# A selective-scan kernel: the softplus correction on VectorE, three summed terms and an h without a spare column

## The chip, the cores and the metric

The kernel runs on one core of a Trainium2 chip. The metric is the time of one execution on the device in microseconds; before the change the median of three runs is 37,437.1 us (37,436.43 to 37,439.46). TensorE multiplies matrices, VectorE (DVE in the rows) does the scans, ScalarE (ACT) the functions, GpSimd (POOL) products, and SyncE (SP) issues the DMAs.

## The reference

Four Mamba-like layers follow one another on x of 8 x 64 x 64 x 96 in float32. Each normalises in groups, projects to 192 inner channels and a gate, convolves, runs selective scans over the 4096 positions, normalises, gates, projects back and is added to x. Layers 0 and 2 scan in four directions, layer 1 too with every other row reversed, layer 3 in one. The core of each:

```python
delta = jax.nn.softplus(dts + dt_proj_b[None, :, :, None])
def step(h, inp):
    u_t, d_t, b_t, c_t = inp
    dA = jnp.exp(d_t[..., None] * A[None])
    h = dA * h + (d_t * u_t)[..., None] * b_t[:, :, None, :]
    y = jnp.einsum('bkdn,bkn->bkd', h, c_t)
    return (h, y)
```

There are 16 states n for each channel. In the kernel softplus is relu(v) + log(1 + exp(-|v|)), and a correction for what 1 + exp(-|v|) loses by rounding.

## The kernel before

Each layer has an expand stage, a scan stage (`scan_stage`) and a merge stage. The change is in the scan stage. It works on chunks of 1024 positions (CH). A chunk has 3 tiles of 128 rows (channels of a pair of batches), and a tile 16 steps, n = 0 to 15. A body of the loop holds two chunks: one read forward and one read backward in time (in the last layer both forward), so 6 tiles and 96 steps s. Two steps make a pair v, of which there are 48 in a body; `h` is a ring of 4 buffers, one for a pair, each 128 x 2 x 1025.

For each step:

- ScalarE makes `decay` = exp(delta x A) (`decay_of`, L1101), two steps ahead.
- TensorE fills the PSUM buffer `slot` with B spread over the rows (`fill_b`, L898); in the code it stands two steps ahead, and it waits until the scan two steps before has freed the slot. VectorE multiplies it by delta x u (L1036).
- VectorE scans (L1062) into `h[:, :, 1:]`. In every third pair (v % 3 == 2, `on_pool`) GpSimd makes the product instead (`made`, L1283), ScalarE writes the decay into `slot`, and the scan is that of L1058. These steps need neither fill nor multiply.
- Once a pair is scanned, ScalarE saves both last columns as the next chunk's state (`save`, L1109, column CH), and GpSimd gates: it multiplies by C from columns 1.. into columns 0..CH-1 (`gate`, L1262). The last column is not overwritten, so the gate waits for the scans alone.
- TensorE reduces the gated pair into `psy` (`reduce`, L968), in its code at the odd step of the second pair after. A scan of pair v waits for the reduction of pair v - 4, and for the save of it.

Beside this each tile prepares the delta of the next. At set steps n: TensorE projects (n = 0, 1: L916), ScalarE takes relu and the absolute value (2, L1124, L1125), exp and 1 + exp (3, L1130, L1132), the logarithm (4, L1138) and the correction (1 + exp) - 1 (5, L1144). TensorE sums four terms in `psc` (L935: relu, log, minus excess, plus exp, two halves each) at n = 4 to 7, and at n = 8 ScalarE copies the sum to `delta` (L1155). Each engine works through its instructions in the order in which they are written; the waits are on semaphores. The step constants stand at the top: `SUM_AT` gives the step n of each half term, `CORRECTION_AT` is 5. The functions follow.

## Time and profile before

| | |
|---|---|
| median of three runs | 37,437.1 us |
| the profiled execution's own time | 37,436.43 us |
| its span, first to last instruction | 37,434.6 us |
| VectorE busy | 33,867.2 us, 90% |
| GpSimd busy | 31,107.2 us, 83% |
| TensorE busy | 27,489.6 us, 73% |
| ScalarE busy | 19,017.1 us, 51% |
| mean granted TensorE clock | 0.814 |

The profile is of one execution. An engine's busy time leaves out its waits and its register and semaphore instructions. The share is a mean over stages of different kinds; four long stretches, one for each layer, are the scan stages. TensorE's clock is granted at full rate (1.00) or at half (0.50).

### The profile page before, as it was taken

Reading aid. Unit: us, or ns where it says so; the run is one execution under the profiler, and the core shown is the slowest. Engines: PE = TensorE matmul, PEld = TensorE weight load, DVE = VectorE, ACT = ScalarE, POOL = GpSimd, SP = SyncE. Lnnn points to the kernel's source line nnn. Section 1 sums busy time; section 2 is a strip of 40 time slices with the busy share of each in tenths; the row PEclk is TensorE's granted clock in tenths of the full one; section 3 lists DMA queues with packets and bytes.
Section 4 is the critical chain, followed back from the end, with each engine's and each line's share of the span. In section 5 each row is a group of like instructions: output and inputs, shape, how many; then the busy total and the mean of one; then the engine's idle time right before and its main releaser. Section 6 shows DMA issues by size and latency. Waiting matters only on the chain. (4 is left out here: it accounts for less than half of the span.)

```text
span 37434.6 us, 335995 instructions
## 1 busy us (share of the span) xinstructions
PE 27489.6 (73%) x77616; PEld 7503.9 (20%) x77616; DVE 33867.2 (90%) x18423; ACT 19017.1 (51%) x23286; POOL 31107.2 (83%) x7776
## 2 busy tenths in 40 slices
PE   5777777777766777777777766777777777766777
PEld 2111111111122111111111112111111111112114
DVE  6999999999977999999999977999999999976993
ACT  4555555555534555555555534555555555534551
POOL 1999999999962999999999962999999999974994
PEclk7888888888878888888888878888888888877886
DMA  4666666666675666666666675666666666675665
GB/s 152 165 165 168 165 164 166 164 163 165 165 232 174 165 164 165 163 165 164 165 163 163 164 227 174 165 164 163 166 164 166 163 165 165 164 230 184 165 163 176
DMA packets 2388306, 6376.98 MB, mean 170 GB/s; under 512 B 691536, under 2 KB 836304, under 8 KB 2376400
## 3 DMA queue, kind: packets, MB, share of 16 engines
q1 hardware_dynamic: 2386640, 6362.76, 63.4%
q14 instruction: 1595, 13.07, 0.1%
q8 instruction: 71, 1.16, 0.0%
HBM read 2961.86 MB, written 764.47 MB: 100 GB/s over the span
## 5 line engine op out<-in xcount | busy, mean ns | idle before, releaser
L1262 POOL TENSOR_TENSOR h<-h,c 128x2048 f32<-128x2048 f32 x4992 | 20800.0, 4176 | 2260.4 <-DVE h L1062 1988.6
L1062 DVE TENSOR_TENSOR_SCAN h<-decay,state,slot 128x1024 f32<-128x1024 f32 x6656 | 15625.1, 2348 | 814.5 <-ACT state L1206 33.2
L968 PE MATMUL psy<-h,t_fold 128*32 128x512 f32 x40000 | 11515.0, 746 | 0.0
L898 PE MATMUL slot<-bc,pick 96*128 96x512 bf16 x13328 | 4969.0, 466 | 7855.6 <-DVE h L1058 4802.3
L1036 DVE TENSOR_TENSOR slot<-du,slot 128x1024 f32<-128x1024 f32 x6656 | 8048.1, 1209 | 675.1 <-PE slot L898 569.1
L1101 ACT ACTIVATE decay<-delta,na 128x1024 f32<-128x1024 f32 x6664 | 7570.4, 1145 | 1817.4 <-DVE h L1062 1640.1
L1283 POOL TENSOR_TENSOR made<-du,b 128x2048 f32<-128x2048 f32 x1664 | 7531.6, 4526 | 151.3 <-DMA b<-bcdram 121.9
L1058 DVE TENSOR_TENSOR_SCAN h<-slot,state,made 128x1024 f32<-128x1024 f32 x3328 | 7609.3, 2327 | 4.6 <-ACT slot L1101 4.5
L1101 ACT ACTIVATE slot<-delta,na 128x1024 f32<-128x1024 f32 x3328 | 3716.7, 1117 | 6373.7 <-DVE h L1062 6367.5
L968 PEld LDWEIGHTS psy<-h,t_fold 128*32 128x32 f32 x40000 | 2165.1, 127 | 7917.9 <-issue 7576.5
L898 PEld LDWEIGHTS slot<-bc,pick 96*128 96x128 bf16 x13328 | 868.5, 104 | 13935.0 <-DVE h L1058 7655.2
L1275 POOL TENSOR_TENSOR du<-delta,u 128x1024 f32<-128x1024 f32 x628 | 1478.4, 2354 | 2352.8 <-ACT delta L1155 2352.8
L1109 ACT COPY state<-h 128x2 f32<-128x2 f32 x4992 | 925.7, 185 | 3961.3 <-DVE h L1062 2839.7
L916 PE MATMUL psc<-dts,wdt 32*128 32x512 f32 x2512 | 2171.5, 974 | 0.9 <-ACT dts L1189 0.9
L1653 POOL TENSOR_TENSOR ya<-ya,yb 128x1024 f32<-128x1024 f32 x360 | 999.9, 2786 | 858.8 <-DMA ub<-useq 792.5
L906 PE MATMUL psc<-u,wx 128*96 128x512 f32 x2544 | 1530.5, 705 | 0.4 <-DMA bdt<-in_bdt 0.3
L1597 DVE SCALAR_TENSOR_TENSOR total<-ub,dsum,ya 128x1024 f32<-128x1024 f32 x240 | 474.2, 1982 | 901.1 <-DMA ub<-useq 519.2
L935 PE MATMUL psc<-log,t_ident 128*128 128x512 f32 x2512 | 1220.5, 608 | 51.0 <-ACT log L1138 46.9
L1124 ACT ACTIVATE relu<-psc,bdt 128x1024 f32<-128x1024 f32 x628 | 694.9, 1107 | 1053.7 <-PE psc L916 1053.7
L935 PE MATMUL psc<-relu,t_ident 128*128 128x512 f32 x2512 | 1214.4, 606 | 9.2 <-ACT ex L1125 9.2
L935 PE MATMUL psc<-excess,t_less 128*128 128x512 f32 x2512 | 1203.2, 601 | 0.0
L935 PE MATMUL psc<-ex,t_ident 128*128 128x512 f32 x2512 | 1181.5, 592 | 0.0
(111 smaller groups left out, 18699.7 us busy)
## 6 DMA issues: line engine op xcount, KB each, us to landing
delta<-delta SPq DMA_DIRECT2D x10048, 128.0 KB, 2.6
du<-du SPq DMA_DIRECT2D x10048, 128.0 KB, 2.7
c<-bcdram SPq DMA_DIRECT2D x6720, 128.0 KB, 2.8
b<-bcdram SPq DMA_DIRECT2D x6688, 128.0 KB, 3.0
u<-useq SPq DMA_DIRECT2D x212, 1536.0 KB, 6.6
yseq<-ybuf SPq DMA_DIRECT2D x624, 512.0 KB, 2.9
ya<-yseq SPq DMA_DIRECT2D x420, 512.0 KB, 4.3
yb<-yseq SPq DMA_DIRECT2D x360, 512.0 KB, 5.3
```

Of the source, the lines that this page charges most:

```text
L898: mm = pe.matmul(slot[s % 2][:, cols], pick[:, rows_of, :], bc[q % 2][:, cols], start=True, stop=True)
L906: mm = pe.matmul(psc[0:96, HALF[a]], wx[q][:, s, :], u[q][:, s, HALF[a]], start=(s == 0), stop=(s == TILES - 1))
L916: pe.matmul(psc[:, HALF[a]], wdt[q][:, t, :], dts[q][:, HALF[a]], start=True, stop=True)\
L935: mm = pe.matmul(psc[:, HALF[a]], T["less" if term == 2 else "ident"][:, :], (relu, log, excess, ex)[term][:, HALF[a]], start=(term == 0), ...
L968: mm = pe.matmul(psy[rows, cols], T["fold"][:, :], h[v % H_RING][:, c, cols], start=(v % QUADS == 0), stop=(v % QUADS == QUADS - 1), skip_ ...
L1036: dve.tensor_tensor(slot[s % 2][:], du4[j % DU_RING][:, s % 2, :], slot[s % 2][:], ALU.mult)\
L1058: dve.tensor_tensor_scan(out, slot[s % 2][:, order], made[p % MADE_RING][:, s % 2, order], first, ALU.mult, ALU.add).then_inc(sem["h_ready ...
L1062: dve.tensor_tensor_scan(out, decay[s % DECAY_RING][:, order], slot[s % 2][:, order], first, ALU.mult, ALU.add).then_inc(sem["h_ready"], 1)
L1101: act.activation(dst[:], delta4[j % DELTA_RING][:, s % 2, :], ACT.Exp, scale=na[q][:, k:k + 1])\
L1262: pool.tensor_tensor(both[:, :, 0:CH], both[:, :, 1:], c4[g][:, order].unsqueeze(1).broadcast_to((P, 2, CH)), ALU.mult)\
L1275: pool.tensor_tensor(du[:], delta[:], u[q][:, t, :], ALU.mult).then_inc(sem["du_ready"], 1)
L1283: pool.tensor_tensor(made[k % MADE_RING][:], du4[j % DU_RING][:], b4[k % B_RING][:].unsqueeze(1).broadcast_to((P, 2, CH)), ALU.mult)\
```

## The change

Four edits, of which the first two belong together:

- The correction is now one instruction of VectorE: ScalarE writes 1 + exp into `psc` (PSUM) and VectorE computes excess = (psc - 1) - exp, at n = 5 between the multiply and the scan. ScalarE's `correction` goes.
- TensorE sums three terms and not four (the term `ex` is now within `excess`). Their six halves stand at n = 6, 6, 6, 7, 7, 7. Before, the eight halves stood at 4, 4, 5, 5, 6, 6, 7, 7.
- `h` has 1024 columns. The scan writes in the order of the positions (backwards in a backward chunk), so neither the gate nor the copy of `psy` reverses anything, and the gate writes where it reads. As it overwrites the last column, it waits for ScalarE's save of the state; the scan's own wait for the save goes.
- The table `minus_one` goes.

```diff
-SUM_AT = (4, 4, 5, 5, 6, 6, 7, 7)
+SUM_AT = (6, 6, 6, 7, 7, 7)
...
-        h = ring("h", H_RING, (P, 2, CH + 1))
+        h = ring("h", H_RING, (P, 2, CH))
...
                     if term == 0 and a == 0:
                         pe.wait_ge(sem["relu_ready"], A + 1)
-                        pe.wait_ge(sem["abs_ready"], A + 1)
+                        pe.wait_ge(sem["excess_ready"], A + 1)
...
-                    if term == 2 and a == 0:
-                        pe.wait_ge(sem["excess_ready"], A + 1)
-                    if term == 3 and a == 0:
-                        pe.wait_ge(sem["exp_ready"], A + 1)
                     mm = pe.matmul(psc[:, HALF[a]], T["less" if term == 2 else "ident"][:, :],
-                                   (relu, log, excess, ex)[term][:, HALF[a]], start=(term == 0), stop=(term == 3),
-                                   skip_group_check=True)
+                                   (relu, log, excess)[term][:, HALF[a]], start=(term == 0), stop=(term == 2))
...
                         dve.wait_ge(sem["reduced"], C0 * UNITS + (v + 1 + REDUCE_LAG))
-
-                        dve.wait_ge(sem["state_saved"], C0 * UNITS + (v + 1))
...
-                    out = h[v % H_RING][:, s % 2, 1:]
+                    out = h[v % H_RING][:, s % 2, order]
...
+                def correction(A):
+                    dve.wait_ge(sem["one_plus_ready"], A + 1)
+                    dve.scalar_tensor_tensor(out=excess[:], in0=psc[:], scalar=1.0, in1=ex[:], op0=ALU.subtract,
+                                             op1=ALU.subtract).then_inc(sem["excess_ready"], 1)
...
+                            if n == CORRECTION_AT:
+                                correction(C0 * TILES + after)
                             scan(C0, body, s, g)
...
-                    act.activation(excess[:], ex[:], ACT.Identity, bias=1.0)\
+                    act.activation(psc[:], ex[:], ACT.Identity, bias=1.0)\
...
-                def correction(A):
-                    act.wait_ge(sem["one_plus_ready"], A + 1)
-                    act.activation(excess[:], excess[:], ACT.Identity, bias=T["minus_one"][:, 0:1])\
-                        .then_inc(sem["excess_ready"], 1)
...
-                    act.copy(ybuf[:], psy[:, order]).then_inc(sem["y_copied"], 1)
+                    act.copy(ybuf[:], psy[:]).then_inc(sem["y_copied"], 1)
...
-                    pool.wait_ge(sem["h_ready"], C0 * STEPS + (2 * v + 2 + H_START))
+                    pool.wait_ge(sem["state_saved"], C0 * UNITS + (v + 2))
...
-                    pool.tensor_tensor(both[:, :, 0:CH], both[:, :, 1:],
-                                       c4[g][:, order].unsqueeze(1).broadcast_to((P, 2, CH)), ALU.mult)\
+                    pool.tensor_tensor(both[:], both[:], c4[g][:].unsqueeze(1).broadcast_to((P, 2, CH)), ALU.mult)\
                         .then_inc(sem["gated"], 1)
```

TensorE in the body's second tile, from the fills of steps 4 and 5 (`slot`) to the reduction of step 7 (`psy`), before; x2 is the two halves, a row without it one half:

```order
L898 MATMUL slot_1<-bc_1,pick 128x512 x2
L898 MATMUL slot_1<-bc_1,pick 128x512 x2
L968 MATMUL psy<-h_1,t_fold 32x512 x4
L935 MATMUL psc<-relu,t_ident 128x512 x2
L935 MATMUL psc<-log,t_ident 128x512 x2
L968 MATMUL psy<-h_1,t_fold 32x512 x4
L898 MATMUL slot_1<-bc_1,pick 128x512 x2
L935 MATMUL psc<-excess,t_less 128x512 x2
L898 MATMUL slot_1<-bc_1,pick 128x512 x2
L935 MATMUL psc<-ex,t_ident 128x512 x2
L968 MATMUL psy<-h_1,t_fold 32x512 x4
```

And after, from the same two fills:

```order
L896 MATMUL slot_1<-bc_1,pick 128x512 x2
L896 MATMUL slot_1<-bc_1,pick 128x512 x2
L961 MATMUL psy<-h_1,t_fold 32x512 x4
L961 MATMUL psy<-h_1,t_fold 32x512 x4
L896 MATMUL slot_1<-bc_1,pick 128x512 x2
L929 MATMUL psc<-relu,t_ident 128x512 x2
L929 MATMUL psc<-log,t_ident 128x512
L896 MATMUL slot_1<-bc_1,pick 128x512 x2
L929 MATMUL psc<-log,t_ident 128x512
L929 MATMUL psc<-excess,t_less 128x512 x2
L961 MATMUL psy<-h_1,t_fold 32x512 x4
L896 MATMUL slot_1<-bc_1,pick 128x512 x2
```

In this tile steps 6 and 7 are a GpSimd pair, so steps 4 and 5 hold no fill. Before, the relu and log terms stood between the two reductions; now the reductions follow each other, and relu, log and excess stand behind the fill of step 8, with the fill of step 9 between the halves of log. The last reduction of both pieces is step 7's.

VectorE in the same tile, steps 4 and 5 and the first scan of the GpSimd pair, before (a scan is named like a scalar_tensor_tensor here):

```order
L1036 TENSOR_TENSOR slot_0<-du_0_0,slot_0 128x1024
L1062 SCALAR_TENSOR_TENSOR h_0<-decay_0,state,slot_0 128x1024
L1036 TENSOR_TENSOR slot_0<-du_0_0,slot_0 128x1024
L1062 SCALAR_TENSOR_TENSOR h_0<-decay_0,state,slot_0 128x1024
L1058 SCALAR_TENSOR_TENSOR h_0<-slot_0,state,made_0 128x1024
```

And after:

```order
L1029 TENSOR_TENSOR slot_0<-du_0_0,slot_0 128x1024
L1053 SCALAR_TENSOR_TENSOR h_0<-decay_0,state,slot_0 128x1024
L1029 TENSOR_TENSOR slot_0<-du_0_0,slot_0 128x1024
L1060 SCALAR_TENSOR_TENSOR excess<-psc,ex 128x1024
L1053 SCALAR_TENSOR_TENSOR h_0<-decay_0,state,slot_0 128x1024
L1049 SCALAR_TENSOR_TENSOR h_0<-slot_0,state,made_0 128x1024
```

The correction stands between the multiply and the scan of step 5; nothing else moves on VectorE.

## Rows read from the trace of the kernel before

**Rows 1.** The page, part 1: busy time, share of the span, instructions.
```profile
PE 27489.6 (73%) x77616; PEld 7503.9 (20%) x77616; DVE 33867.2 (90%) x18423; ACT 19017.1 (51%) x23286; POOL 31107.2 (83%) x7776
```
**Rows 2.** Windows: the first scan stage, and all four summed.
```profile
core 0: us, PE busy (x) PEld busy (x) DVE busy (x) ACT busy (x) POOL busy (x), PEclk, DMA share, GB/s
800.30:10582.80 9782.50, 7387.83 (x21238) 1850.78 (x21238) 9418.86 (x5119) 5298.54 (x6597) 9101.67 (x2238) 0.83 0.64 164
...
sum 31855.80, PE 24094.55 PEld 6036.50 DVE 30611.22 ACT 17227.16 POOL 29577.40; mean PE 6023.64 PEld 1509.13 DVE 7652.81 ACT 4306.79 POOL 7394.35
```
**Rows 3.** Groups by line: out<-in, shapes, count | busy us, mean ns | idle before.
```profile
L1262 POOL TENSOR_TENSOR h<-h,c 128x2048 f32<-128x2048 f32 x4992 | 20800.0, 4176 | 2260.4 <-DVE h L1062 1988.6 <-DVE h L1058 271.7
...
L1062 DVE TENSOR_TENSOR_SCAN h<-decay,state,slot 128x1024 f32<-128x1024 f32 x6656 | 15625.1, 2348 | 814.5 <-ACT state L1206 33.2
...
L1036 DVE TENSOR_TENSOR slot<-du,slot 128x1024 f32<-128x1024 f32 x6656 | 8048.1, 1209 | 675.1 <-PE slot L898 569.1 <-issue 103.0
...
L1058 DVE TENSOR_TENSOR_SCAN h<-slot,state,made 128x1024 f32<-128x1024 f32 x3328 | 7609.3, 2327 | 4.6 <-ACT slot L1101 4.5
...
L1283 POOL TENSOR_TENSOR made<-du,b 128x2048 f32<-128x2048 f32 x1664 | 7531.6, 4526 | 151.3 <-DMA b<-bcdram 121.9 <-DMA du<-du 24.6
...
L1275 POOL TENSOR_TENSOR du<-delta,u 128x1024 f32<-128x1024 f32 x628 | 1478.4, 2354 | 2352.8 <-ACT delta L1155 2352.8
```
**Rows 4.** Timeline, VectorE, second tile of a body: start, duration, [wait before].
```profile
1323.84 1.23 DVE L1036 TENSOR_TENSOR slot<-du,slot 128x1024 f32<-128x1024 f32 x1 [1.00 <-PE slot L898]
...
1325.20 2.35 DVE L1062 TENSOR_TENSOR_SCAN h<-decay,state,slot 128x1024 f32<-128x1024 f32 x1
...
1327.46 1.21 DVE L1036 TENSOR_TENSOR slot<-du,slot 128x1024 f32<-128x1024 f32 x1
...
1328.78 2.35 DVE L1062 TENSOR_TENSOR_SCAN h<-decay,state,slot 128x1024 f32<-128x1024 f32 x1
...
1331.04 4.56 DVE L1058 TENSOR_TENSOR_SCAN h<-slot,state,made 128x1024 f32<-128x1024 f32 x2
...
1342.70 1.21 DVE L1036 TENSOR_TENSOR slot<-du,slot 128x1024 f32<-128x1024 f32 x1
```
**Rows 5.** Groups by line: scalar_tensor_tensor of VectorE in the other stages.
```profile
L1597 DVE SCALAR_TENSOR_TENSOR total<-ub,dsum,ya 128x1024 f32<-128x1024 f32 x240 | 474.2, 1982 | 901.1 <-DMA ub<-useq 519.2 <-POOL ya L1653 381.8
...
L547 DVE SCALAR_TENSOR_TENSOR acc<-xp,convw,ps_t 128x1024 f32<-128x1024 f32 x144 | 183.6, 1275 | 224.1 <-PE ps_t L351 207.3 <-ACT ready L459 16.8
```
**Rows 6.** Timeline, TensorE, the same tile.
```profile
1319.21 3.63 PE L968 MATMUL psy<-h,t_fold 128*32 128x512 f32 x8
...
1324.31 1.91 PE L968 MATMUL psy<-h,t_fold 128*32 128x512 f32 x8
...
1330.27 1.91 PE L968 MATMUL psy<-h,t_fold 128*32 128x512 f32 x8
...
1333.42 0.61 PE L898 MATMUL slot<-bc,pick 96*128 96x512 bf16 x2 [1.24 <-DVE h L1058]
```
**Rows 7.** Windows just before the same tile and in its first steps.
```profile
1310.00:1313.70 3.70, 0.46 (x3) 0.11 (x2) 3.70 (x3) 2.49 (x4) 2.48 (x2) 1.00 0.32 71
...
1313.70:1323.90 10.20, 10.20 (x19) 2.11 (x18) 8.96 (x6) 6.70 (x8) 9.89 (x3) 0.50 0.64 158
```
**Rows 8.** Timeline, TensorE: the sum of the first tile, ahead of the loop.
```profile
750.60 3.61 PE L935 MATMUL psc<-relu,t_ident 128*128 128x512 f32 x4 [2.30 <-ACT ex L1125]
...
754.04 1.88 PE L935 MATMUL psc<-log,t_ident 128*128 128x512 f32 x4
...
755.76 1.88 PE L935 MATMUL psc<-excess,t_less 128*128 128x512 f32 x4
```
**Rows 9.** Timeline, all engines, steps 2 to 4 of a tile: scans, gate, save.
```profile
5031.37 4.57 DVE L1058 TENSOR_TENSOR_SCAN h<-slot,state,made 128x1024 f32<-128x1024 f32 x2
...
5036.01 4.18 POOL L1262 TENSOR_TENSOR h<-h,c 128x2048 f32<-128x2048 f32 x1 [0.31 <-DVE h L1058]
...
5038.75 0.18 ACT L1109 COPY state<-h 128x2 f32<-128x2 f32 x1
```

More of the change, by code:

```diff
@@ L927, in add_up @@
                         pe.wait_ge(sem["relu_ready"], A + 1)
-                        pe.wait_ge(sem["abs_ready"], A + 1)
+                        pe.wait_ge(sem["excess_ready"], A + 1)
                     if term == 1 and a == 0:
                         pe.wait_ge(sem["log_ready"], A + 1)
-                    if term == 2 and a == 0:
-                        pe.wait_ge(sem["excess_ready"], A + 1)
-                    if term == 3 and a == 0:
-                        pe.wait_ge(sem["exp_ready"], A + 1)
                     mm = pe.matmul(psc[:, HALF[a]], T["less" if term == 2 else "ident"][:, :],
-                                   (relu, log, excess, ex)[term][:, HALF[a]], start=(term == 0), stop=(term == 3),
-                                   skip_group_check=True)
-                    if term == 3 and a == HALVES - 1:
+                                   (relu, log, excess)[term][:, HALF[a]], start=(term == 0), stop=(term == 2))
+                    if term == 2 and a == HALVES - 1:
                         mm.then_inc(sem["summed"], 1)
@@ L983, in _ @@
                     project_delta(0, 0, 0, a)
-                for term in range(4):
+                for term in range(3):
                     for a in range(HALVES):
@@ L1068, in _ @@
                     dve.memset(h[j][:], 0.0).then_inc(sem["zeroed"], 1)
+                correction(0)
                 per_g = (2 if both_ways else 1) * NCH // BODY_CHUNKS
@@ L1077, in _ @@
                                 multiply(C0, body, s)
+                            after = s // NS + 1
+                            if n == CORRECTION_AT:
+                                correction(C0 * TILES + after)
                             scan(C0, body, s, g)
@@ L1108, in save @@
                     q = v // UNITS
-                    act.copy(state[:, q if both_ways else 0, k:k + 2], h[v % H_RING][:, :, CH])\
+                    act.copy(state[:, q if both_ways else 0, k:k + 2], h[v % H_RING][:, :, 0 if backward(q) else CH - 1])\
                         .then_inc(sem["state_saved"], 1)
@@ L1192, in _ @@
                 logarithm(0)
-                correction(0)
                 take_delta(0, 0)
@@ L1232, in _ @@
                                 logarithm(C0 * TILES + after)
-                            if n == CORRECTION_AT:
-                                correction(C0 * TILES + after)
                             if (t, n) == HI_AT:
@@ L1245, in _ @@
                         save(C0, BU - 1)
-                copy_y(NC, 0, BODY_CHUNKS - 1)
+                copy_y(NC, 0)
             @block.gpsimd
```

15 lines of the change are left out of this document (6 added, 9 removed).

## The prediction

> **What bounds the kernel now.** I read the page's busy shares first [rows 1]: VectorE 90% and GpSimd 83% of the span. Then the busy time in the first scan stage [rows 2]: VectorE is busy 9,418.9 of 9,782.5 us (96%), GpSimd 93%, TensorE 76%. All four scan stages together are 31,855.8 of the 37,434.6 us, and the change touches nothing that takes time outside them, so the case is decided there. The groups by line [rows 3] say what VectorE does: two kinds of scan of 2.35 and 2.33 us and the multiply of 1.21 us, 6656 + 3328 + 6656 of them, 31.3 ms in all. Its idle time is small: 814.5 us before the scans of L1062, which is mostly the short gap between a multiply and the scan that waits for it, and 675.1 us before the multiplies, 569.1 of it put down to TensorE's fill of `slot`. The timeline of one tile [rows 4] shows both: 1327.46 to 1328.78 is a multiply's start to its scan's start, 1.32 us; the step's other part, scan start to the next start, is 2.26 us (1328.78 to 1331.04); and the multiply at 1323.84 stands behind 1.00 us of waiting for a fill. So VectorE sets the time, and anything added in its queue counts in full unless it falls into such a wait.
>
> A body of the loop has 6 tiles of 16 steps; 32 of its 96 steps take their product from GpSimd. Two thirds of 96 steps at 3.58 us and one third at 2.28 us (4.56 / 2 in [rows 4]) are 302 us; 32 bodies of the first stage take 9,782.5 / 32 = 305.7 us each. That difference, 3.6 us a body, is all that VectorE loses to others now. There are 104 bodies and 624 tiles in the loops, and 4 more tiles before them.
>
> **Edit 1, the correction moves from ScalarE to VectorE.** It stands once per tile, between the multiply and the scan of step 5. The operation has one input in PSUM and one in SBUF and no row before. Nearest is L547, also a scalar_tensor_tensor of 1024 with one input in PSUM: 1275 ns [rows 5]. From below, the multiply L1036 with 1209 ns; from above, L1597 with 1982 ns, whose two inputs are both in SBUF while GpSimd works beside it. I take 1275: L1036 runs at 1209 beside a GpSimd that is 93% busy, so one SBUF input costs nothing there.
> The Trainium skill (GPSIMD Engine Reference, section 1, Specifications) says that GpSimd contends with VectorE instructions that have two SBUF inputs; the trace agrees as far as L1597's mean against L547's goes, and by it the new operation, with one, stays at the low price.
> Path cost: VectorE starts the next instruction some 0.09 us before the last one's 2.35 us are over (2.26 against 2.35, [rows 4]). Between a multiply and its scan the new instruction takes the place of the wait: 1.12 to its start and 1.19 to the scan's, 2.31 against 1.32, so +0.99 us. In 2 tiles of 6 step 5 belongs to a GpSimd pair, where no multiply stands, and it costs 1.19. Mean 1.06 x 624 = 660 us; bounds 0.93 x 624 = 580 (at 1209) and, at 1982, 1.76 x 624 = 1,100. Its wait on ScalarE's 1 + exp should cost nothing, since that is written two loop steps earlier; behind the waiting instruction stand the scan of step 5 and so everything. ScalarE loses one pass a tile, which is off the path.
>
> **Edit 2, three terms summed and not four, all at steps 6 and 7.** TensorE loses the `ex` term, but steps 4 and 5 are now without sums and 6 and 7 hold one and a half terms each. The order above shows it for the second tile of a body, whose steps 6 and 7 are a GpSimd pair: no fill stands in steps 4 and 5, so TensorE is left with two reductions. Today the relu and log terms fill the time between the reductions at 1324.31 and 1330.27 [rows 6]. After, the two reductions of 1.91 end near 1328.1 and TensorE waits until the fill at 1333.42, now 1.0 us later: about 6 us idle. Such a gap lowers the clock: with 0.46 us busy in the 3.7 us from 1310.0 the granted clock is 1.00, and in the next 10.2 us, with TensorE busy throughout, it is 0.50 [rows 7]; a reduction takes 3.63 us there and 1.91 otherwise [rows 6], and the two halves of a term 3.61 against 1.88 [rows 8].
> The Trainium skill (TensorE: Matmul & The Clock Gate, Part 1) has the half rate as the default state, which activity releases; that fits these rows, and speaks against thinning steps 4 and 5.
> What it costs: counted from the fill of step 8 (start 1333.42), TensorE must get through two fills, three terms, a reduction and the fill of step 10 before the multiply of step 10 (1342.70), 9.28 us. Start to start at full clock a term is 1.72 (754.04 to 755.76, [rows 8]), a reduction 1.74, a fill 0.45 and the last one 0.6 to its end: 0.9 + 5.2 + 1.7 + 0.6 = 8.4, in time by 0.9. Each microsecond at half clock adds half a microsecond. The half-clock stretches of the rows last 3.4 us from the sum's start (750.60 to 754.04, [rows 8]) and 10.2 us [rows 7]: 8.4 + 1.7 or 8.4 + 5.1 us of the 9.28, a stall of 0.8 to 4.2 us. I take 5.2 us at half clock, nearer to the stretch in which sums ran: 8.4 + 2.6 - 9.28 = 1.7 us. It applies to 2 tiles of 6. In 2 others steps 8 and 9 are the pair; the sums start after step 5's reduction, 9.7 us of work for 11.7 us (two steps of 3.58, two of 2.28): 0 to 3.1, I take 0.6. In the last 2, steps 10 and 11 are the pair, no fill is due, but ScalarE's copy of the sum stands ahead of its decay of step 10: 0 to 1.5, I take 0.4. Per body 2 x 2.7 = 5.4 us, x 104 = 560 us; bounds 0 and 2 x 8.8 x 104 = 1,830.
>
> **Edit 3, h without its spare column, and gated in place.** GpSimd now waits for ScalarE's save of the state and not for the scan. That save comes late where ScalarE is in the softplus work or a decay: in [rows 9] two scans end at 5035.94, their gate starts at 5036.01 and their save only at 5038.75, 2.7 us later. Behind that gate wait GpSimd's next product (`made`), which a pair some two pairs on scans from, and TensorE's reduction, which frees h for the scans four pairs on. GpSimd's work per body is 48 x 4.18 + 16 x 4.53 + 6 x 2.35 = 287 us [rows 3] of 305.7, and a reduction stands more than a pair's scans behind its gate; both take in a delay of 3 us. I price it at 0. Also one wait leaves every even scan. From multiply to scan it is 1.36 us in an even step and 1.32 in an odd one (1323.84 to 1325.20, 1327.46 to 1328.78, [rows 4]), and an even step has two waits more; 0.03 us on 4,992 scans is 150 us at most, 0 at least. The longer one comes in two thirds of the pairs and only in part from this wait: I take -50. The reversed views change no stream length: 0, bounds 0 and 0.
>
> **Sum.** 660 + 560 - 50 = +1,170 us on the profiled execution's 37,436.4 us, which stands 0.7 us below the median of the three runs: 38,610 us, 3.1% slower.
>
> **The rivals.**
> B, the clock holds or TensorE's slack covers the bunching: only the new VectorE instruction counts. 37,436 + 660 - 50 = 38,050. For it: TensorE has less work, and VectorE gives it 1 us at step 5. Against: the 6 us gap.
> C, each bunch runs at half clock to its end, as the 10.2 us stretch did: 37,436 + 660 + 1,830 - 50 = 39,880. Against: these sums use all 128 rows and columns and the short stretch of [rows 8] ended during the first of them.
> D, GpSimd becomes the bound. The gate takes 4,176 ns with its output one element off its input, made takes 4,526 with everything aligned [rows 3]. If the aligned gate costs the latter, GpSimd has 64 x 4.53 + 14 = 304 us a body, and a wait for a save of 1.35 us (half of the 2.7 above) in each of 16 rounds of three gates brings 325.6 against 305.7: +20 x 104 = +2,070, 39,500. Against: GpSimd waits for saves only when it is ahead.
> The Trainium skill (GPSIMD Engine Reference, section 3.1) gives 4497 ns for a two-input operation over 2048 elements; made's row is near it, the gate's below; by that figure D's load would be the same within 2 us a body.
> E, the other side: the new instruction only fills waits. VectorE's 569.1 us of waiting for fills goes, since TensorE has one term less, and the operation costs its lower bound: 37,436 + 580 - 569 - 50 = 37,397, no change. It decides only if the wait at step 4 [rows 4] disappears. Against: that wait comes from steps 0 and 1, before the sums, which are not changed.
>
> **How the numbers follow.** Forecast 47%, B 25%, C 15%, D 10%, E 3%. 0.2%, 75 us, is about what a measurement can tell from no change. A, B, C and D are all slower: 96% with a little of E; same 3%; faster 1%. Range: from B's lower side (580 and -150: 37,870), rounded to 37,900, up to 39,600, which takes in D and leaves out most of C.
>
> **What would show it.** VectorE's busy time up by about 800 us, with a group of 628 near 1.28 us; a wait of 1 to 3 us for fills before step 10 of the second and fifth tile, TensorE's clock at half in step 6; the old wait before step 4 still there; gates at 4.18 us. Wrong if the new instruction is over 1.5 us or waits for ScalarE, if fill waits total as before (B), if gates near 4.5 us and scans wait for `made` or for reductions (D).

## The result, and the profile after

The changed kernel takes 38,453.8 us (median of four runs, 38,447.9 to 38,469.7) against 37,438.3 for the kernel before beside it: a ratio of 1.027, with an interval of 1.0253 to 1.0286. The forecast was 38,610 with a range of 37,900 to 39,600. The profiled execution of after takes 38,402.8 us, 966 more than before's 37,436.4, and the working below is on these two.

The page of after, the busy line that answers to [rows 1]:

```profile
PE 27194.9 (71%) x75104; PEld 7272.2 (19%) x75104; DVE 34558.5 (90%) x19050; ACT 18333.0 (48%) x22658; POOL 32818.9 (85%) x7776
```

VectorE is busy 691.3 us longer. TensorE is busy 295 us less although more of it runs at half clock: the mean granted clock is 0.775 against 0.814. The windows of the scan stages show where the time went; the first stage and the sum of the four, to be held against [rows 2]:

```profile
806.70:10880.50 10073.80, 7320.09 (x20470) 1784.71 (x20470) 9632.39 (x5311) 5090.42 (x6405) 9631.07 (x2238) 0.78 0.65 160
...
sum 32819.60, PE 23810.95 PEld 5808.56 DVE 31306.24 ACT 16546.79 POOL 31291.75; mean PE 5952.74 PEld 1452.14 DVE 7826.56 ACT 4136.70 POOL 7822.94
```

The scan stages are 963.8 us longer, so all of the loss is there. The groups by line of after (busy us, mean ns, then the idle time ahead of the group and what ended it), against [rows 3]:

```profile
L1252 POOL TENSOR_TENSOR h<-h,c 128x2048 f32<-128x2048 f32 x4992 | 22507.8, 4525 | 1236.6 <-ACT state L1111 1234.2
...
L1053 DVE TENSOR_TENSOR_SCAN h<-decay,state,slot 128x1024 f32<-128x1024 f32 x6656 | 15615.8, 2346 | 717.5 <-ACT state L1199 38.3 <-issue 30.4 <-PE psy L961 1.6
...
L1029 DVE TENSOR_TENSOR slot<-du,slot 128x1024 f32<-128x1024 f32 x6656 | 8050.2, 1209 | 968.7 <-PE slot L896 897.5 <-issue 39.3 <-DMA du<-du 26.6
...
L1060 DVE SCALAR_TENSOR_TENSOR excess<-psc,ex 128x1024 f32<-128x1024 f32 x628 | 758.6, 1208 | 62.4 <-ACT psc L1134 62.4
```

Four readings. The new instruction takes 1208 ns and waits for ScalarE only 62.4 us in all, over four times. The multiplies' idle time rises from 675.1 to 968.7, the part put down to fills from 569.1 to 897.5. (Of before's 569.1 us, 249 stand before the first multiply of a body and 321 before step 4 of the second, third, fifth and sixth tile; the first of these places has 200 us in after, so the rise is in the others.) The idle time before L1053 falls from 814.5 to 717.5. And the gate takes 4525 ns where it took 4176. On VectorE the balance is 691.3 busy + 293.6 + 62.4 + 13.7 (before L1049) - 97.0 = 964 of the 966 us.

The timeline of the second tile of a body, on VectorE and TensorE, from the reduction of step 5 to the multiply of step 10 (start, duration, the wait ahead in brackets). The last five rows are of the third tile: the multiply of step 4, the fill for step 7 and the reduction of step 5 behind it, and the fill and the multiply of step 10:

```profile
1503.84 1.91 PE L961 MATMUL psy<-h,t_fold 128*32 128x512 f32 x8 [1.28 <-ACT ybuf L1172]
1504.67 1.22 DVE L1060 SCALAR_TENSOR_TENSOR excess<-psc,ex 128x1024 f32<-128x1024 f32 x1
1505.80 2.34 DVE L1053 TENSOR_TENSOR_SCAN h<-decay,state,slot 128x1024 f32<-128x1024 f32 x1
1508.05 4.57 DVE L1049 TENSOR_TENSOR_SCAN h<-slot,state,made 128x1024 f32<-128x1024 f32 x2
...
1510.43 1.04 PE L896 MATMUL slot<-bc,pick 96*128 96x512 bf16 x2 [4.68 <-DVE h L1049]
1511.26 3.62 PE L929 MATMUL psc<-relu,t_ident 128*128 128x512 f32 x4
...
1514.67 1.62 PE L929 MATMUL psc<-log,t_ident 128*128 128x512 f32 x2
...
1516.76 1.23 DVE L1029 TENSOR_TENSOR slot<-du,slot 128x1024 f32<-128x1024 f32 x1 [0.57 <-PE slot L896]
1517.42 1.88 PE L929 MATMUL psc<-excess,t_less 128*128 128x512 f32 x4
...
1521.07 1.04 PE L896 MATMUL slot<-bc,pick 96*128 96x512 bf16 x4
1521.72 1.23 DVE L1029 TENSOR_TENSOR slot<-du,slot 128x1024 f32<-128x1024 f32 x1 [1.28 <-PE slot L896]
...
1553.52 1.23 DVE L1029 TENSOR_TENSOR slot<-du,slot 128x1024 f32<-128x1024 f32 x1 [1.29 <-PE slot L896]
...
1561.76 1.03 PE L896 MATMUL slot<-bc,pick 96*128 96x512 bf16 x2 [3.89 <-DVE h L1053]
1562.72 3.63 PE L961 MATMUL psy<-h,t_fold 128*32 128x512 f32 x8
...
1573.84 1.04 PE L896 MATMUL slot<-bc,pick 96*128 96x512 bf16 x4
1574.48 1.23 DVE L1029 TENSOR_TENSOR slot<-du,slot 128x1024 f32<-128x1024 f32 x1 [1.16 <-PE slot L896]
```

TensorE ends the reduction at 1505.75, waits 4.68 us for the pair's first scan, and then its fill and the relu term run slowly: 3.62 us for a term that takes 1.88 at full clock. The multiplies of steps 9 and 10 wait 0.57 and 1.28 us. In the third tile the idle stretch is one of 3.89 us, the fill behind it takes 1.03 and the reduction of step 5 itself 3.63 us, and the fill of step 10 is late by 1.16. The windows over these stretches of the second tile (third column from the end: the granted clock):

```profile
1505.80:1510.40 4.60, 0.00 (x0) 0.00 (x0) 4.60 (x4) 2.23 (x3) 3.38 (x2) 0.85 0.60 199
1510.40:1513.90 3.50, 3.47 (x6) 1.56 (x7) 3.40 (x3) 2.40 (x4) 3.50 (x1) 0.50 0.21 62
1514.60:1521.70 7.10, 7.10 (x22) 2.41 (x21) 5.16 (x3) 2.36 (x4) 5.15 (x2) 0.91 0.51 158
```

TensorE does nothing for 4.6 us and the clock falls within them, the next 3.5 us run at 0.50 (the lower level, 1.2 GHz), and it comes back during the bunch.

The same, worked out over all 104 bodies: the mean time from the start of one scan to the start of the next, us, for the scans of steps 4 and 10 in the tiles in which a multiply stands there (counted up to the scan named; an undisturbed step is 3.58), and the mean of a body. The columns on the right are experiments told below.

```
                  before  after    e1    e12    e11    e14
step 4,  tile 2    4.42    4.19   4.34   4.26   4.16   4.09
step 4,  tile 3    4.43    4.50   4.70   4.70   4.47   3.60
step 4,  tile 5    4.50    3.61   4.34   4.40   3.66   3.81
step 4,  tile 6    4.43    3.63   4.13   4.15   3.75   3.59
step 10, tile 2    3.60    4.79   4.89   4.91   4.80   3.57
step 10, tile 3    3.58    4.90   4.89   4.89   4.92   4.92
step 10, tile 5    3.60    4.77   4.72   4.72   4.76   3.58
step 10, tile 6    3.58    4.85   4.98   4.96   4.82   4.17
a body           306.41  315.68 318.16 318.18 315.65 311.02
```

After against before, a body: the new instruction, 0.93 us in tiles 2, 3, 5 and 6 and 1.05 to 1.07 in tiles 1 and 4, +5.84; step 10, with the 0.55 and 0.12 us of step 9 in tiles 2 and 5, +5.61; step 4, -1.85; step 1 of tile 5, +0.21; many even scans a little earlier, -0.54. Together 9.27 us, 964 us over 104 bodies.

### The profile page after: what moved, and what is told of

Its sections match the earlier page's. It is cut to its first block and busy times, and to the rows that moved or that the text cites. A ratio compares the mean times of both kernels' runs of the same rounds, so it can differ in the third digit from the quotient of the medians.

```text
span 38401.1 us, 329722 instructions
## 1 busy us (share of the span) xinstructions
PE 27194.9 (71%) x75104; PEld 7272.2 (19%) x75104; DVE 34558.5 (90%) x19050; ACT 18333.0 (48%) x22658; POOL 32818.9 (85%) x7776
## 5 line engine op out<-in xcount | busy, mean ns | idle before, releaser
L1252 POOL TENSOR_TENSOR h<-h,c 128x2048 f32<-128x2048 f32 x4992 | 22507.8, 4525 | 1236.6 <-ACT state L1111 1234.2
L1053 DVE TENSOR_TENSOR_SCAN h<-decay,state,slot 128x1024 f32<-128x1024 f32 x6656 | 15615.8, 2346 | 717.5 <-ACT state L1199 38.3
L961 PE MATMUL psy<-h,t_fold 128*32 128x512 f32 x40000 | 12158.1, 783 | 265.7 <-ACT ybuf L1172 265.7
L896 PE MATMUL slot<-bc,pick 96*128 96x512 bf16 x13328 | 5068.1, 477 | 8872.2 <-DVE h L1049 5586.0
L1029 DVE TENSOR_TENSOR slot<-du,slot 128x1024 f32<-128x1024 f32 x6656 | 8050.2, 1209 | 968.7 <-PE slot L896 897.5
L1049 DVE TENSOR_TENSOR_SCAN h<-slot,state,made 128x1024 f32<-128x1024 f32 x3328 | 7625.9, 2326 | 18.3 <-ACT slot L1103 18.3
L914 PE MATMUL psc<-dts,wdt 32*128 32x512 f32 x2512 | 1922.7, 870 | 0.9 <-ACT dts L1183 0.9
L929 PE MATMUL psc<-relu,t_ident 128*128 128x512 f32 x2512 | 1670.1, 800 | 22.8 <-DVE excess L1060 22.8
L1150 ACT COPY delta<-psc 128x1024 f32<-128x1024 f32 x628 | 635.0, 1011 | 2005.3 <-PE psc L929 2005.3
L904 PE MATMUL psc<-u,wx 128*96 128x512 f32 x2544 | 1457.5, 672 | 18.3 <-DMA bdt<-in_bdt 17.0
L929 PE MATMUL psc<-log,t_ident 128*128 128x512 f32 x2512 | 1327.5, 624 | 0.0
```

The lines of the kernel that those rows point to most:

```text
L896: mm = pe.matmul(slot[s % 2][:, cols], pick[:, rows_of, :], bc[q % 2][:, cols], start=True, stop=True)
L904: mm = pe.matmul(psc[0:96, HALF[a]], wx[q][:, s, :], u[q][:, s, HALF[a]], start=(s == 0), stop=(s == TILES - 1))
L914: pe.matmul(psc[:, HALF[a]], wdt[q][:, t, :], dts[q][:, HALF[a]], start=True, stop=True)\
L929: mm = pe.matmul(psc[:, HALF[a]], T["less" if term == 2 else "ident"][:, :], (relu, log, excess)[term][:, HALF[a]], start=(term == 0), sto ...
L961: mm = pe.matmul(psy[rows, cols], T["fold"][:, :], h[v % H_RING][:, c, cols], start=(v % QUADS == 0), stop=(v % QUADS == QUADS - 1), skip_ ...
L1029: dve.tensor_tensor(slot[s % 2][:], du4[j % DU_RING][:, s % 2, :], slot[s % 2][:], ALU.mult)\
```

## The experiments

Medians in us with the lowest and highest run, the ratio to the kernel before beside it with its interval, and the waits of VectorE's multiplies put down to TensorE's fills (before 569.1, after 897.5):

| | median | ratio | fill waits |
|---|---|---|---|
| e1, edits 1 and 2 only | 38,665.4 (38,654 to 38,689) | 1.0326 [1.0309, 1.0344] | 1075.0 |
| e2, edit 3 only | 37,588.8 (37,564 to 37,601) | 1.0038 [1.0024, 1.0053] | 669.1 |
| e3, after without the instruction | 37,748.3 (37,721 to 37,778) | 1.0078 [1.0062, 1.0095] | 793.9 |
| e4, sums from step 5 | 38,037.0 (38,029 to 38,040) | 1.0158 [1.0141, 1.0175] | 506.5 |
| e6, both inputs in SBUF | 39,707.4 (39,702 to 39,713) | 1.0608 [1.0590, 1.0626] | 986.2 |
| e7, fill ahead of reduction | 38,431.3 (38,427 to 38,454) | 1.0269 [1.0251, 1.0286] | 428.8 |
| e8, before with four spare columns | 37,444.2 (37,417 to 37,486) | 1.0005 [0.9995, 1.0014] | 569.3 |
| e10, e1 with four spare columns | 38,626.6 (38,620 to 38,639) | 1.0319 [1.0301, 1.0336] | 1055.2 |
| e11, e12 without the scan's wait | 38,395.6 (38,380 to 38,417) | 1.0256 [1.0239, 1.0273] | 896.2 |
| e12, e1 with gates after saves | 38,666.5 (38,656 to 38,671) | 1.0328 [1.0311, 1.0345] | 1075.1 |
| e13, before with zero passes | 37,431.2 (37,426 to 37,465) | 0.9999 [0.9989, 1.0008] | 485.4 |
| e14, reductions repeated | 37,940.8 (37,931 to 37,949) | 1.0135 [1.0118, 1.0152] | 467.7 |

**e3: the instruction alone.** After, with VectorE's instruction left out: `excess` is filled with zeros once, and TensorE's sums wait for ScalarE's 1 + exp in its place.

```diff
-                            if n == CORRECTION_AT:
-                                correction(C0 * TILES + after)
```

> The kernel after without the correction's VectorE instruction; excess is zero, so the output lacks the rounding correction. TensorE sums the same three terms at steps 6 and 7 and waits for 1 + exp. My theory: the instruction's 5.9 us a body (620 us) go, the waits before step 10 stay (about 900 us before the multiplies in all): 37,750 to 37,950. Rival, the instruction alone makes the loss and the sums' place costs nothing: 37,400 to 37,500. Second rival, removing it also closes the gap before step 6 and with it the clock's fall: waits before the multiplies fall by 300 us or more, 37,500 to 37,700.

It is 705 us below after by the medians and 625 between the two profiled executions; the instruction's direct cost is 5.84 x 104 = 607 us of that. The waits hardly move in sum: without the instruction the multiplies wait 103.6 us less for fills (897.5 to 793.9) but 158.0 us more for `du` (26.6 to 184.6), 1003.9 us in all against 968.7. So the instruction fills next to no waits: rival E has nothing for it. What is left, 302 us over its own before (37,446.0), is edits 2 and 3.

**e4: where the sums stand.** One table in after.

```diff
-SUM_AT = (6, 6, 6, 7, 7, 7)
+SUM_AT = (5, 5, 6, 6, 7, 7)
```

> The kernel after with one table changed: the six half terms at steps 5, 5, 6, 6, 7, 7 and not 6, 6, 6, 7, 7, 7. VectorE's instruction is the same. My theory (bunched sums at half clock make TensorE late for step 10): the clock is up when step 6 comes, the waits before the multiplies fall from 897 us to 300 to 600, time 38,050 to 38,250. Rival, TensorE's lateness comes from elsewhere (the reductions, the gates) and the sums' place has no part: 38,400 to 38,500.

The three terms are the same work in both; moving three of the six halves one step ahead gives back 417 us, and the fill waits go to 506.5, under those of before. In tiles 2 and 5 step 10 takes 3.58 and 3.57 us again; in tiles 3 and 6 it still takes 4.72 and 4.40. That shows that the place of the sums costs it, but not yet whether by the clock or by the pile of work.

**e14: the gap filled with work.** After, with the reduction of step 5 done three times over in the second and fifth tile: TensorE gets more work, in the idle stretch and nowhere else. The output is not the reference's.

```diff
+                    for again in range(2 if v in (TILE_UNITS, 4 * TILE_UNITS) else 0):
+                        for cols in HALF:
+                            for c in range(2):
+                                rows = slice(first + GROUP * c, first + GROUP * c + GROUP)
+                                mm = pe.matmul(psy[rows, cols], T["fold"][:, :], h[v % H_RING][:, c, cols],
+                                               start=False, stop=False, skip_group_check=True)
```

> The kernel after, where in the second and fifth tile of each body the reduction that stands in step 5 is done three times over (its output then is not the reference's); the sums' place is unchanged. It fills the idle time of TensorE before step 6 with 3.8 us of the same work. Theory, the clock: it is at full rate when the sums of these two tiles start, and their waits before step 10 (1.7 and 1.3 us a body) fall to under 0.4 us: 38,150 to 38,300. Rival, the bunch is late by its amount of work whatever the clock: unchanged or more, 38,450 to 38,600.

The timeline of the same tile in e14, TensorE and the multiply of step 10:

```profile
1498.42 3.63 PE L968 MATMUL psy<-h,t_fold 128*32 128x512 f32 x16
...
1503.67 0.61 PE L896 MATMUL slot<-bc,pick 96*128 96x512 bf16 x2 [1.62 <-DVE h L1055]
1504.12 1.88 PE L929 MATMUL psc<-relu,t_ident 128*128 128x512 f32 x4
...
1512.93 1.21 DVE L1035 TENSOR_TENSOR slot<-du,slot 128x1024 f32<-128x1024 f32 x1
```

Its windows over the idle stretch that was, and over the relu term:

```profile
1497.60:1503.60 6.00, 4.46 (x22) 1.26 (x18) 6.00 (x5) 3.12 (x4) 4.27 (x2) 1.00 0.69 200
1503.60:1507.00 3.40, 3.33 (x10) 1.53 (x11) 3.38 (x3) 2.31 (x4) 3.40 (x1) 1.00 0.12 28
```

With 755 us more of reductions the kernel is 513 us faster, and all of TensorE's work together takes only 50 us more than in after (27,244.8 against 27,194.9), since the rest of it runs faster. The clock stays at 1.00, the relu term takes 1.88 us and not 3.62, and the multiply of step 10 has no wait. The bunch behind is the same in both, so by itself it costs nothing in these tiles; the gap ahead of it does, by the clock. Step 10 of tile 3, where no work was added, keeps its wait (4.92).

The gain is more than I expected (38,150 to 38,300), because it does not end in these two tiles. Steps 9 and 10 of tiles 2 and 5 give 3.1 us a body, 321 us. The rest is mostly step 4 of tile 3 (4.50 to 3.60) and step 10 of tile 6 (4.85 to 4.17). At the first of these the clock is up as well: over the bodies its mean in steps 0 to 2 of tile 3 is 0.81, 0.86 and 0.78, against 0.55, 0.54 and 0.53 in after. How the added work of tile 2 leads to that, and what changed in tile 6, no run separates. The groups of e14 with the repeated reductions and the multiplies:

```profile
L968 PE MATMUL psy<-h,t_fold 128*32 128x512 f32 x3328 | 755.1, 592 | 0.0
...
L1035 DVE TENSOR_TENSOR slot<-du,slot 128x1024 f32<-128x1024 f32 x6656 | 8045.7, 1209 | 535.3 <-PE slot L896 467.7 <-DMA du<-du 54.3 <-issue 10.1
```

Between the two profiled executions lie 472 us; 430 of them are fill waits (897.5 to 467.7).

**e1 and e2: the parts apart.** e1 is after with edit 3 undone, e2 is before with edit 3 alone.

```diff
 e2 on before:
-        h = ring("h", H_RING, (P, 2, CH + 1))
+        h = ring("h", H_RING, (P, 2, CH))
-                        dve.wait_ge(sem["state_saved"], C0 * UNITS + (v + 1))
-                    pool.wait_ge(sem["h_ready"], C0 * STEPS + (2 * v + 2 + H_START))
+                    pool.wait_ge(sem["state_saved"], C0 * UNITS + (v + 2))
```

> The kernel after with edit 3 undone: h has its spare column again, the gate waits for the scans and writes one element lower, the scan waits for the save. Edits 1 and 2 stay. My theory (the loss is the VectorE instruction and TensorE's lateness before step 10; GpSimd is never the limit): gates back at 4.18 us, time within 100 us of the kernel after (38,454), rather above it by up to 70 us for the scan's extra wait: 38,400 to 38,550. Rival, GpSimd's slower gates (4.53 us) and their wait for the save are part of the loss: several hundred us faster than the kernel after, 37,900 to 38,200.

> The kernel before with edit 3 alone: h of 1024 columns, gate in place, gate waits for the save. My theory: gates at 4.53 us, no wait of VectorE changes, a gain of 0 to 100 us from the scan's lost wait: 37,340 to 37,440. Rival, GpSimd is part of the loss: 37,600 to 38,000, with scans or multiplies that wait longer.

Edit 3 alone costs 143 us, and beside edits 1 and 2 it gains 211 (38,453.8 against 38,665.4). Neither theory had that. The groups of e2:

```profile
L1060 DVE TENSOR_TENSOR_SCAN h<-decay,state,slot 128x1024 f32<-128x1024 f32 x6656 | 15621.9, 2347 | 732.3 <-ACT state L1203 23.7 <-DVE slot L1036 16.0 <-issue 4.0
...
L1036 DVE TENSOR_TENSOR slot<-du,slot 128x1024 f32<-128x1024 f32 x6656 | 8051.2, 1210 | 853.1 <-PE slot L898 669.1 <-DMA du<-du 180.7
```

The scans' idle time shrinks as expected (814.5 to 732.3), but the multiplies wait 178 us longer: 100.0 us more for fills, and 180.7 us for `du` from a DMA in place of the 103.0 us that the row of before puts down to "issue". Some 104 of the 180.7 stand before the first multiply of a body, where before has a wait of the same length under the other name; 77 are new. By scan starts the loss is in three places of a body: step 13 of tiles 1 and 4 (+1.08 and +0.80 us, fills) and step 0 of tile 4 (+0.88, `du`). Against it step 4 is shorter by 1.17 us in the four tiles together. Its timeline at step 13 of tile 1 and, the last row, at step 0 of tile 4:

```profile
1757.86 4.57 DVE L1056 TENSOR_TENSOR_SCAN h<-slot,state,made 128x1024 f32<-128x1024 f32 x2
...
1759.99 2.34 POOL L1270 TENSOR_TENSOR du<-delta,u 128x1024 f32<-128x1024 f32 x1
...
1763.01 3.73 PE L906 MATMUL psc<-u,wx 128*96 128x512 f32 x4 [2.15 <-DMA bdt<-in_bdt]
...
1766.53 1.06 PE L898 MATMUL slot<-bc,pick 96*128 96x512 bf16 x2
...
1767.63 1.23 DVE L1036 TENSOR_TENSOR slot<-du,slot 128x1024 f32<-128x1024 f32 x1 [1.62 <-PE slot L898]
...
1878.43 1.23 DVE L1036 TENSOR_TENSOR slot<-du,slot 128x1024 f32<-128x1024 f32 x1 [1.16 <-DMA du<-du]
```

The same place in before:

```profile
1749.05 2.39 POOL L1275 TENSOR_TENSOR du<-delta,u 128x1024 f32<-128x1024 f32 x1
...
1750.51 4.57 DVE L1058 TENSOR_TENSOR_SCAN h<-slot,state,made 128x1024 f32<-128x1024 f32 x2
...
1753.34 2.92 PE L906 MATMUL psc<-u,wx 128*96 128x512 f32 x4
```

GpSimd's `du` starts 2.13 us after the pair's scans in e2 and 1.46 us ahead of them in before. TensorE's projection of `u` starts 5.15 us after the scans and not 2.83, behind a wait for a DMA, and takes 3.73 us where it took 2.92, and the fill behind it is late; in tile 4 the spread copy of `du` itself is late. The load waited for (`bdt`, issued by SyncE) stands in SyncE's program behind waits for gates and for `du`: it is issued at 1755.44 in e2, 2.42 us ahead of the pair's scans, and at 1744.90 in before, 5.61 us ahead. So the delay of GpSimd most likely has a price after all, by way of the DMA queue, though GpSimd is nowhere the bound.

**e8 and e10: the gate's duration.** Before (e8) and e1 (e10) with four spare columns, so that the gate's output lies 16 bytes from its input and not 4.

```diff
-        h = ring("h", H_RING, (P, 2, CH + 1))
+        h = ring("h", H_RING, (P, 2, CH + 4))
-                    pool.tensor_tensor(both[:, :, 0:CH], both[:, :, 1:],
+                    pool.tensor_tensor(both[:, :, 0:CH], both[:, :, 4:],
```

> The kernel before with four spare columns of h and not one: the scan writes from column 4 and the gate from columns 4.. to 0.., so that input and output lie 16 bytes apart; nothing waits otherwise. If the alignment of the gate's operands sets its time, gates take 4.5 us as in the kernel with edit 3 alone, and VectorE waits for the du copies as there; the time then is 37,500 to 37,620 if the gate's duration is what edit 3 alone cost, and 37,440 to 37,480 if it was the wait for the save. Rival, writing to the very place that is read makes the gate slow: gates at 4.18 us and 37,440.

> Edits 1 and 2 with four spare columns of h: gates wait for the scans alone, as in the kernel with one spare column (38,665), and differ from it in their duration alone if alignment sets it. Theory: later and longer gates spread TensorE's reductions, which keeps its clock and is why the kernel after (38,454) beats the one-column kernel; then with gates of 4.5 us this one comes to 38,400 to 38,550. Rival, the late start behind the save or the scan's lost wait makes that difference: 38,620 to 38,700.

The gate of e8:

```profile
L1262 POOL TENSOR_TENSOR h<-h,c 128x2048 f32<-128x2048 f32 x4992 | 22511.9, 4531 | 597.7 <-DVE h L1062 595.0
```

So working in place is not what makes the gate slow: 16 bytes apart it takes 4.53 us too. What makes it 4.18 us with one spare column is the offset of 4 bytes or the length of a row of `h` (1025 elements against 1028 and 1024); the two change together here. Alone the slower gate costs nothing (1.0005, and GpSimd's waits shrink from 2260.4 to 597.7 in its place), and e10 is within 39 us of e1, so my theory for it, that longer gates are why after beats e1, fell. e2's loss needs something besides the slower gate: the gate's wait for the save, the scan's lost wait or the order in which the scan writes. The timelines speak for the first; none of them was tried alone on before.

**e12 and e11: the two waits of edit 3, one at a time, on e1.** In e12 the gate waits for the save; in e11 the scan's own wait for it goes as well.

```diff
 e12 on e1:
-                    pool.wait_ge(sem["h_ready"], C0 * STEPS + (2 * v + 2 + H_START))
+                    pool.wait_ge(sem["state_saved"], C0 * UNITS + (v + 1 + H_RING))
 e11 on e12:
-                        dve.wait_ge(sem["state_saved"], C0 * UNITS + (v + 1))
```

> Edits 1 and 2 with h's spare column (38,665) and the gate waiting for the save, as in the kernel after; the scan's own wait for the save is kept. The kernel after is 211 us faster than the one-column kernel. If the gate's late start is what does it: 38,450 to 38,530. Rival, the scan's lost wait does it: 38,640 to 38,700.

> The same, and the scan's wait for the save taken out: the waits are now those of the kernel after, and only the spare column, the gate's 4.18 us and the reversed reads differ. If waits alone make the 211 us: 38,430 to 38,480. The lost wait by itself is worth 0.03 us on each even scan that follows a multiply, some 65 us: this kernel should be that much under the one with both waits. Rival, the shape of h matters (reversed reads, shorter buffers): 38,550 to 38,650.

The two groups of VectorE in e12:

```profile
L1054 DVE TENSOR_TENSOR_SCAN h<-decay,state,slot 128x1024 f32<-128x1024 f32 x6656 | 15619.9, 2347 | 808.2 <-ACT state L1201 39.7 <-DVE slot L1029 39.2
...
L1029 DVE TENSOR_TENSOR slot<-du,slot 128x1024 f32<-128x1024 f32 x6656 | 8056.0, 1210 | 1132.6 <-PE slot L896 1075.1 <-issue 51.6
```

And in e11:

```profile
L1053 DVE TENSOR_TENSOR_SCAN h<-decay,state,slot 128x1024 f32<-128x1024 f32 x6656 | 15620.5, 2347 | 718.5 <-ACT state L1200 39.8 <-issue 30.3 <-DVE slot L1029 2.4
...
L1029 DVE TENSOR_TENSOR slot<-du,slot 128x1024 f32<-128x1024 f32 x6656 | 8053.7, 1210 | 956.2 <-PE slot L896 896.2 <-issue 40.9 <-DMA du<-du 13.5
```

e12 equals e1: here the late gate costs nothing. e11 is 271 us faster than e12 (266 between the profiled executions) by one semaphore wait that is always long met: the save ended at least 17 us earlier. 90 us stand before the scans, the gap ahead of an even scan being 133 ns with the wait and 104 without. The rest, 179, are fill waits, and the table puts most of them at step 4 of tiles 5 and 6 (4.40 and 4.15 against 3.66 and 3.75). I had expected 65 us in all. e11's body is after's to 0.03 us. So what edit 3 gains beside the others is the scan's wait; its gate is worth nothing or some 60 us of loss (the intervals overlap). The clock goes with it: in steps 0 to 2 of tile 6, ahead of that wait, its mean over the bodies is 0.66, 0.66 and 0.63 in e12 and 0.93, 0.93 and 0.88 in e11 (0.97, 0.97 and 0.91 in after). Why a few hundredths of a microsecond a scan tip the clock there stays open: no run separates it.

**e6: the same instruction from SBUF.** After, with 1 + exp written to SBUF, so that both inputs lie there.

```diff
-                    act.activation(psc[:], ex[:], ACT.Identity, bias=1.0)\
+                    act.activation(excess[:], ex[:], ACT.Identity, bias=1.0)\
...
-                    dve.scalar_tensor_tensor(out=excess[:], in0=psc[:], scalar=1.0, in1=ex[:], op0=ALU.subtract,
+                    dve.scalar_tensor_tensor(out=excess[:], in0=excess[:], scalar=1.0, in1=ex[:], op0=ALU.subtract,
```

> The kernel after with 1 + exp written to SBUF and not to PSUM, so that VectorE's new instruction has two inputs in SBUF; the sums' place is unchanged. If VectorE and GpSimd contend for such an instruction, it takes over 1.9 us in the mean beside a GpSimd that is 95% busy, against 1.21, or the gates beside it do: at least 0.7 us x 624, 38,900 to 39,700. Rival, no contention: 38,400 to 38,500.

Its group, and its durations (lowest, median, highest, ns):

```profile
L1060 DVE SCALAR_TENSOR_TENSOR excess<-excess,ex 128x1024 f32<-128x1024 f32 x628 | 1927.5, 3069 | 62.6 <-ACT excess L1134 62.6
...
L1060 DVE SCALAR_TENSOR_TENSOR excess<-excess,ex x628: 1194/2688/5594, 754.5 to 39010.1; 128x1024 f32<-128x1024 f32 x157
```

The same work takes 3069 ns on average and not 1208. What decides is whether GpSimd is within an instruction at its start. Two of the 628, VectorE and GpSimd:

```profile
13120.33 4.49 POOL L1252 TENSOR_TENSOR h<-h,c 128x2048 f32<-128x2048 f32 x1
...
13120.67 5.24 DVE L1060 SCALAR_TENSOR_TENSOR excess<-excess,ex 128x1024 f32<-128x1024 f32 x1
...
13230.86 1.20 DVE L1060 SCALAR_TENSOR_TENSOR excess<-excess,ex 128x1024 f32<-128x1024 f32 x1
...
13231.07 5.38 POOL L1252 TENSOR_TENSOR h<-h,c 128x2048 f32<-128x2048 f32 x1 [1.17 <-ACT state L1111]
```

In the first, the gate runs already and ends at 13124.82; VectorE's instruction ends 1.09 us after it. In the second GpSimd is idle at the start, VectorE takes 1.20 us, and the gate that starts 0.21 us later takes 5.38 us. So it is throughout: in 202 cases GpSimd was idle at the start and the instruction took 1.19 to 1.23 us; in the 426 others it took up to 5.59, and in 425 of them it ended 1.08 to 1.09 us after GpSimd's instruction did. In after, with one input in PSUM, it took 1.20 to 1.22 us in the 543 cases in which GpSimd was busy at its start. The kernel is 1,254 us slower than after; 1,169 of them are this row. The upper bound of the prediction, 1982, was of a stage with little GpSimd work.

**e7: a way to be faster than before.** Before, with the next step's fill put ahead of the reduction in the odd steps.

```diff
-                        fill_b(C0, s + FILL_LAG)
+                        if s % 2 == 1 or s == 0:
+                            fill_b(C0, s + FILL_LAG)
...
+                        if s % 2 == 1 and s < BS - 1:
+                            fill_b(C0, s + FILL_LAG + 1)
                         if s % 2 == 1:
                             reduce(C0, s // 2 - REDUCE_LAG)
```

> The kernel before with one change of TensorE's order: in odd steps the next step's fill stands ahead of the reduction. Theory: VectorE's waits before step 4 come from a reduction of 3.6 us at half clock that stands ahead of a fill; moved behind it the waits before the multiplies fall from 569 to under 250 us, 37,100 to 37,250. Rival, TensorE is late by its total of steps 0 to 3 and the wait only moves: 37,400 to 37,450.

The scans' group in e7:

```profile
L1065 DVE TENSOR_TENSOR_SCAN h<-decay,state,slot 128x1024 f32<-128x1024 f32 x6656 | 15622.5, 2347 | 1946.7 <-PE psy L968 1296.2 <-ACT state L1209 33.0
```

My theory fell. The fill waits shrink by 140 us, but the reductions now stand behind fills that wait for scans, and scans wait 1296.2 us for reductions, which before was no wait at all.

**e13: e14's trick on before.** Reductions next to a GpSimd pair get a second pass with zero weights, so that the sum does not change.

```diff
+                    if extra:
+                        passes = ("zero", "real") if v % QUADS == QUADS - 1 else ("real", "zero")
...
-                            reduce(C0, s // 2 - REDUCE_LAG)
+                            reduce(C0, s // 2 - REDUCE_LAG, (s + 1) % BS // 2 in on_pool)
```

> The kernel before, where each reduction that stands beside a GpSimd pair (16 of 48 in a body, where no fill is due) also adds the same data times zero weights, which leaves the output as it is. It is an attempt at a version better than both. Theory: TensorE's clock stays up through steps 10 to 3 and the waits before step 4 (569 us before the multiplies in all) fall by half or more: 37,100 to 37,300. Rival, the 1.9 us more of work in each makes TensorE later than the clock gives back: 37,450 to 37,800.

The groups of VectorE in e13:

```profile
L1042 DVE TENSOR_TENSOR slot<-du,slot 128x1024 f32<-128x1024 f32 x6656 | 8047.2, 1209 | 610.9 <-PE slot L898 485.4 <-issue 123.4
L1064 DVE TENSOR_TENSOR_SCAN h<-slot,state,made 128x1024 f32<-128x1024 f32 x3328 | 7606.5, 2326 | 58.8 <-ACT slot L1107 54.4 <-issue 2.0 <-PE psy L973 1.8
```

The mean clock rises to 0.858 and the fill waits fall by 84 us, but 54 us of new waits stand before the other scans, and the time does not move. This way of keeping the clock up buys nothing on before, where I had expected 37,100 to 37,300; no kernel here beats it.

## Why the prediction was right in its sum, and where not

- **What bounds.** Held. VectorE's balance closes on 964 of 966 us, GpSimd and ScalarE are never what the scans wait for at length (18.3 us before L1049). The 3.6 us a body given as all that VectorE loses to others was too low, since the waits before the multiplies alone are 675.1 / 104 = 6.5; the forecast's sum does not use it.
- **Edit 1, 660 us.** Measured 607, by scan starts. The price of the new row was the step that was off: 1275 ns taken, 1208 found, as for the multiply that gave the lower bound. The bound itself was worked out wrongly: 0.93 holds for the four tiles with a multiply in step 5, with the two others the mean at 1209 ns is 0.99 and the bound 618, not 580, and so B's lower side 37,900 and not 37,870. Measured: 0.93 in those four tiles, 1.05 to 1.07 in the two, 0.97 in the mean. The multiply L1036, one input in PSUM and one in SBUF, was the nearer row than L547, which has a pointer as its scalar. The Trainium skill (GPSIMD Engine Reference, section 1, Specifications) says that a VectorE instruction with two SBUF inputs contends with GpSimd; e6 agrees with 3069 ns against 1208, and the size is far above the row on which I had it.
- **Edit 2, 560 us.** Measured 5.61 x 104 = 583 in after, the mechanism (gap, half clock, late fill) shown by e14 for tiles 2 and 5, which are 3.03 of the 5.61 us; the gap is 4.7 us, where the prediction had about 6. The Trainium skill (TensorE: Matmul & The Clock Gate, Part 1) calls half rate the default that activity releases; e14's 1.00 with the gap filled against 0.50 without agrees. The terms were mis-sized: I gave 1.7 us to tiles 2 and 5, 0.6 to tiles 3 and 6 and 0.4 to tiles 1 and 4. They measured 1.73 and 1.30, 1.32 and 1.26, and 0. Tiles 3 and 6 got too little: I let their sums alone run at half clock, and there the reduction of step 5 does so too (3.63 us at 1562.72), behind an idle stretch of its own (3.89 us), which I put down to the emptied step 4. That is argued from the rows and not tested by a run; e4, which leaves step 4 empty too, keeps most of the wait there. Tiles 1 and 4 got something for a ScalarE copy that was in time. The two errors cancel. e1, without edit 3, measured 640 here.
- **The old wait before step 4, said to stay.** Failed. It stays in tiles 2 and 3 (4.19 and 4.50 us) and is gone in tiles 5 and 6 (3.61 and 3.63): 1.85 x 104 = 192 us less than forecast. The reason I gave, that steps 0 and 1 are not changed, left out that the scans there are: in e1 and e12, which keep the scan's wait for the save, step 4 of tile 5 is 4.34 and 4.40, and the clock ahead of it differs with that wait (e11 against e12).
- **Edit 3, -50 us.** Failed in size and, alone, in sign: +143 on before, -211 beside edits 1 and 2. I had bounded it at 0 to -150 for the scan's wait and 0 for the gate. The direct part was 82 to 97 us in the idle time before the scans; what it sets off in TensorE's clock and order was not in the sum. That the gate stays at 4.18 us failed too: 4525 ns.
- **The sum.** Edits 1 and 2 came to +1,220 in the forecast and to +1,219 in e1 (38,665.4 against 37,446.0), by errors that cancel: 607 and 640 against 660 and 560, and -27 at step 4. After lies 156 us under the forecast, which is edit 3 with the waits before step 4. That the total came within this is in part luck.
- **Rivals.** B (38,050) falls by the waits before step 10; in tiles 2 and 5 e4 and e14 take them away. C (39,880) falls by the relu row: the half clock ends during the bunch. D had its condition met, gates at 4.53, and not its result: GpSimd's idle time took it up (2260.4 to 1236.6 before the gates), as in e8 (to 597.7). E falls by e3, and its 569 us were not all within reach: 249 of them stand at the start of a body, far from step 4.

## What to carry to other kernels

When an edit takes work from an engine that is not the bound, look at what its order of instructions leaves in that stretch: holes of 4 to 5 us on TensorE cost VectorE 583 us here, while TensorE's busy time fell by only 295 us for the term that was saved. Ask of each new VectorE instruction where its inputs lie while GpSimd runs. Price a removed wait not only by the gap it leaves, and price edits both alone and together: edit 3's sign depended on its company.
